# Batches grouped on the chip into tiles of two adapters at most, with A beside the gate weights

## The edit

A plan is made on the chip during layer 0: VectorE counts the adapters of the 128 batches and gives every batch a place, so that each of the 32 tiles holds batches of at most two adapters. Layer 0 stores by batch, and tiles load, and write out, four batches by number. The gathered A of the two adapters is kept in 64 columns in front of W gate in one tile of memory, so it takes part in the first product of gate; its 16 ranks for gate and up, in high and low parts, for two adapters fill 128 rows of one turned operand. TensorE turns it, and one matmul a block multiplies it with B. The order in TensorE's queue is now first block of gate and up, first half of down, the turn, second half of down, then the low rank parts. Tile 0 is loaded once all of layer 0 is stored.

```diff
-DW = D + BPT * R1
+NA = 2
+AW = NA * 2 * R1
+DW = D + NA * R1
+PCH = BATCH // NCH
...
-    x1_dram = scratch("x1_scratch", (D, TOK))
+    x1_dram = scratch("x1_scratch", (BATCH, P, KD * SEQ))
...
+            def gather_a(two):
+                for j, e in enumerate(two):
+                    sp.dma_start(wg[:, :, 2 * R1 * j:2 * R1 * j + 2 * R1].bitcast(F32),
+                                 a_dram[bass.ds(e, 1)].rearrange("e p (k c) -> (e p) k c", c=2 * R1)).then_inc(a_landed, 16)
...
             def load_tile(i):
-                pool.wait_ge(xt_turned, i)
-                pool.dma_start(xt_in[:], x1_v[:, :, bass.ds(i * P, P)]).then_inc(xt_landed, 16)
+                four = batches(i)
+                after(pool, xt_turned, i)
+                for q, b in enumerate(four):
+                    pool.dma_start(xt_in[:, q].rearrange("p k t -> p (k t)"),
+                                   x1_dram[bass.ds(b, 1)].rearrange("b p c -> (b p) c")).then_inc(xt_landed, 16)
...
+            pool.wait_ge(batch_landed, 16)
+            pool.wait_ge(x1_stored, 16 * NCH)
+            load_tile(0)
...
+            PLAN = {1: plan_counts, 2: plan_sums, 3: plan_bins, 5: plan_batches}
...
+                if c in PLAN:
+                    PLAN[c]()
...
+            def own_t(i, s):
...
+                nc.vector.tensor_tensor(t_own[:].rearrange("p a g r -> p a (g r)"),
+                                        gate_ps[s][:, 0:AW].rearrange("p (a c) -> p a c", a=NA),
+                                        mine.unsqueeze(2).to_broadcast([P, NA, 2 * R1]), ALU.mult).then_inc(t_masked, 1)
+                dve.wait_ge(t_masked, i + 1)
+                for a in range(NA):
+                    twice = t_own[:, a].unsqueeze(3).to_broadcast([P, 2, R1, 2])
+                    nc.vector.tensor_copy(t_rep[:, :, a, 0], twice).then_inc(t_hi_done, 1)
+                dve.wait_ge(t_hi_done, NA * (i + 1))
+                for a in range(NA):
+                    twice = t_own[:, a].unsqueeze(3).to_broadcast([P, 2, R1, 2])
+                    lo(t_rep[:, :, a, 1], twice, t_rep[:, :, a, 0], t_lo_done)
+
+            def take_t(i):
                 dve.wait_ge(t_turned, i + 1)
-                after(dve, up_summed, NB * i)
-                nc.vector.tensor_copy(st[:, 0], t_diag[:]).then_inc(t_hi_done, 1)
-                dve.wait_ge(t_hi_done, i + 1)
-                lo(st[:, 1], t_diag[:], st[:, 0], t_lo_done)
+                nc.vector.tensor_copy(st[:].rearrange("p g c -> p (g c)"), turned_ps[:, 0:2 * P]).then_inc(st_done, 1)
...
             def slot(i, s, at):
                 if has(at, 0):
-                    turn_t(i)
+                    own_t(i, s)
                 if has(at, 1):
                     tile_lo(i + 1, 1 - s)
+                if has(at, 0):
+                    take_t(i)
...
                 if at >= 2:
-                    turn_td(i - 2, last_ps if at == NT + 1 else down_ps)
+                    own_td(i - 2, last_ps if at == NT + 1 else down_ps)
...
-            def low_rank(i, s):
...
-                for k in range(KD):
-                    ranks = a_sb[:, :, 4 * R1 * k:4 * R1 * (k + 1)]
-                    for part in range(2):
-                        mm = nc.tensor.matmul(t_ps, xs[s][part][:, k], ranks, start=(k == 0 and part == 0),
-                                              stop=(k == KD - 1 and part == 1), skip_group_check=True)
-                mm.then_inc(t_summed, 1)
-
-            def wide(i, s, fb, g, summed):
+            def base(i, s, fb, g):
+
+                at = AW + 2 * FO[fb] + g * FN[fb]
+                first = 0 if fb == 0 and g == 0 else at
+                cols = slice(first, at + FN[fb])
...
+            def turn_t(i):
+                pe.wait_ge(t_lo_done, NA * (i + 1))
+                for g in range(2):
+                    mm = nc.tensor.transpose(turned_ps[:, g * P:g * P + P],
+                                             t_rep[:, g].rearrange("p a h r two -> p (a h r two)").bitcast(F32), ident[:])
+                mm.then_inc(t_turned, 1)
...
                 if has(at, 0):
-                    low_rank(i, s)
+                    pe.wait_ge(a_landed, 16 * NA * (i + 1))
+                    pe.wait_ge(xs_lo_done, i + 1)
+                    after(pe, silu_done, NB * i - 1)
+                    base(i, s, 0, 0).then_inc(t_summed, 1)
+                    after(pe, h1_done, NB * i - 1)
+                    base(i, s, 0, 1)
                 if 2 <= at <= NT:
...
-                    down(i - 2, down_ps)
+                    down(i - 2, 0, NF // 2)
                 if has(at, 0):
-                    for fb in range(NB):
-                        after(pe, silu_done, NB * i + fb - 1)
-                        wide(i, s, fb, 0, gate_summed)
+                    turn_t(i)
+                if 2 <= at <= NT:
+                    down(i - 2, NF // 2, NF)
+                if has(at, 0):
+                    pe.wait_ge(st_done, i + 1)
+                    rank_part(i, s, 0, 0, gate_summed)
+                    rank_part(i, s, 0, 1, up_summed)
+                    for fb in range(1, NB):
...
+                        after(pe, silu_done, NB * i + fb - 1)
+                        base(i, s, fb, 0)
+                        rank_part(i, s, fb, 0, gate_summed)
+                        if fb == 1 and at >= 2:
+                            turn_td(i - 2)
                         after(pe, h1_done, NB * i + fb - 1)
-                        wide(i, s, fb, 1, up_summed)
-                        if fb == 0 and at >= 2:
+                        base(i, s, fb, 1)
+                        rank_part(i, s, fb, 1, up_summed)
+                        if fb == 1 and at >= 2:
                             low_rank_out(i - 2, down_ps, bd_sb, bd_landed, 64 * (i - 2) + 64)
```

More of the change, by code:

```diff
@@ L126, in build @@
         first_use.close()
-        y_out = sb("y_out", [P, KD, N], where=only0)
+        y_out = sb("y_out", [P, PCH, KD, SEQ], where=only0)
         h_sb = sb("h_sb", [P, N], where=only0)
@@ L156, in build @@
         s_sb = [sb(f"s_sb{s}", [P, N]) for s in range(2)]
-        res = sb("res", [P, BPT, P])
-        last_hi, last_lo = (wg_hi[:, k, 0:NF * P].rearrange("p (f c) -> p f c", f=NF) for k in range(2))
+        last_hi, last_lo = (wg[:, k, 0:NF * P].rearrange("p (f c) -> p f c", f=NF) for k in range(2))
         last_res = s_sb[0][:]
@@ L260, in store_piece, with store_x1 @@
                     sp.dma_start(rows, src.rearrange("p (two c) -> p two c", two=2)[:, :, 0:2 * FN[fb]]).then_inc(done, 16)
+            def store_x1(c):
+                sp.dma_start(x1_dram[c * PCH:(c + 1) * PCH].rearrange("b p c -> p b c"),
+                             y_out[:].rearrange("p b k t -> p b (k t)")).then_inc(x1_stored, 16)
             def adapters(i):
-                return [sp.value_load(adapter_sb[0:1, bass.ds(i * BPT + b, 1)], min_val=0, max_val=E1 - 1) for b in range(BPT)]
@@ new lines, in gather_a, with gather_b @@
+            def gather_a(two):
+                for j, e in enumerate(two):
+                    sp.dma_start(wg[:, :, 2 * R1 * j:2 * R1 * j + 2 * R1].bitcast(F32),
+                                 a_dram[bass.ds(e, 1)].rearrange("e p (k c) -> (e p) k c", c=2 * R1)).then_inc(a_landed, 16)
+            def gather_b(two, fb):
+                for j, e in enumerate(two):
+                    for h in range(2):
+                        at = 2 * R1 * (2 * j + h)
+                        sp.dma_start(b_sb[at:at + 2 * R1, 2 * FO[fb]:2 * FO[fb] + 2 * FN[fb]].bitcast(F32),
+                                     b_dram[fb][bass.ds(e * (2 * R1), 2 * R1)]).then_inc(b_landed[fb], 16)
@@ new lines, in gather_adn, with gather_bd @@
+            def gather_adn(two):
+                for j, e in enumerate(two):
+                    sp.dma_start(adn_sb[:, j].bitcast(F32),
+                                 adn_dram[bass.ds(e, 1)].rearrange("e p c -> (e p) c")).then_inc(adn_landed, 16)
+            def gather_bd(two, to=bd_sb, done=bd_landed):
+                for j, e in enumerate(two):
+                    for h in range(2):
+                        at = 2 * R1 * (2 * j + h)
+                        sp.dma_start(to[at:at + 2 * R1].bitcast(F32), bd_dram[bass.ds(e * (2 * R1), 2 * R1)]).then_inc(done, 16)
@@ L307, in _ @@
+                if c == 4:
+                    sp.wait_ge(batch_done, 1)
+                    sp.dma_start(batch_dram, batch_col[:]).then_inc(batch_stored, 16)
+                    sp.wait_ge(batch_stored, 16)
+                    sp.dma_start(batch_sb[:], batch_dram.rearrange("b c -> c b")).then_inc(batch_landed, 16)
+            sp.wait_ge(named_landed, 16)
             for s in range(2):
                 sp.wait_ge(parts_stored[s], 16 * stored_all(s))
[L309 to L310 removed]
+            two = adapters(0)
@@ L320, in slot @@
             def slot(i, s, at):
                 if has(at, 1):
-                    named = adapters(i + 1)
+                    two = adapters(i + 1)
                     sp.wait_ge(t_summed, i + 1)
```

(99 more changed lines are left out.)

314 lines of the change are left out of this document (203 added, 111 removed).

## What the kernel has to compute

```python
# layer 1: x (128, 32, 512), F = 1376, adapters of rank 16, idx (128,) drawn from 2..6
def lora_add(base, inp, A, B):
    Ab = A[layer_idx][lora_indices]
    Bb = B[layer_idx][lora_indices]
    t = jnp.einsum('bri,bni->bnr', Ab, inp)
    return base + jnp.einsum('bor,bnr->bno', Bb, t) * SCALE
gate = lora_add(jnp.einsum('bnh,fh->bnf', x, W_gate), x, A_gate, B_gate)
up = lora_add(jnp.einsum('bnh,fh->bnf', x, W_up), x, A_up, B_up)
act = jax.nn.silu(gate) * up
down = lora_add(jnp.einsum('bnf,hf->bnh', act, W_down), act, A_down, B_down)
...
x = x + _L0_cond_ref(x, itok_B_0_7, ...)
x = x + _L1_cond_ref(x, ..., itok_B_2_6, 0)
```

## Where the time went without the edit

| what | before |
|---|---|
| time, median of 3 | 1069.2 us (1067.06 to 1071.24) |
| the profiled execution: time, span | 1068.29 us, 1066.7 us |
| PE busy | 1047.6 us (98%), 5888 matmuls |
| DVE, ACT, POOL busy | 497.7, 222.5, 148.4 us |
| 0 to 163.4 us (layer 0): PE busy, granted clock | 157.86 us, 1.00 |
| 187.43 to 199 us (around tile 1): PE busy, granted clock | 5.68 of 11.57 us, 0.70 |
| 226 to 1040 us: PE busy, granted clock | 814.00 of 814.00 us, 1.00 |
| 1040 to 1066.7 us: PE busy, granted clock | 20.89 of 26.70 us, 0.97 |
| chain that ended last | PE 94%, DMA 2%, DVE 1% |
| DMA | 217.86 MB, 117951 packets, 204 GB/s |

### One profiled run, no edit

One profiled execution on the slowest core, in us unless ns is written; L12 is line 12 of the kernel. 1 busy time (PEld: TensorE's weight loads), 2 busy tenths in 40 slices (PEclk: granted clock), 3 DMA queues, 4 the chain that ended last, 5 costly groups with the idle time before them and its releaser, 6 DMA issues.

```text
span 1066.7 us, 18815 instructions
## 1 busy us (share of the span) xinstructions
PE 1047.6 (98%) x5888; PEld 947.4 (89%) x5888; DVE 497.7 (47%) x1130; ACT 222.5 (21%) x299; POOL 148.4 (14%) x268
## 2 busy tenths in 40 slices
PE   7999999799999999999999999999999999999997
PEld 5888888699999999999999999999999999999997
DVE  5777745544444444444444444444444444444433
ACT  4433422211111111111111111111111111111111
POOL 2110001111111111111111111111111111111110
PEclk9999999899999999999999999999999999999999
DMA  8788768666666667766666666666666766667663
GB/s 275 251 297 307 253 212 267 189 195 204 204 204 200 191 189 202 203 199 191 196 194 199 192 192 187 194 193 192 196 188 200 203 193 187 191 194 203 194 169 82
DMA packets 117951, 217.86 MB, mean 204 GB/s; under 512 B 21025, under 2 KB 75810, under 8 KB 117538
## 3 DMA queue, kind: packets, MB, share of 16 engines
q1 hardware_dynamic: 77250, 124.73, 39.4%
q10 hardware_dynamic: 25632, 46.15, 14.5%
q0 software_dynamic: 15040, 46.61, 13.7%
HBM read 157.52 MB, written 59.90 MB: 204 GB/s over the span
## 4 chain that ended last, share of the span: by engine, by line
PE 94%; DMA 2%; DVE 1%; ACTq 1%; issue 0%; ACT 0%; SPq 0%; DVEq 0%; POOL 0%
PE acc L929 25%; PE rot L839 8%; PE rot L840 8%; PE rot L841 8%; PE acc L839 7%; PE acc L841 7%; PE acc L840 7%; PE aux L839 4%; PE aux L840 4%; PE aux L841 4%; PE rot L904 3%; PE rot L920 2%; PE rot L919 2%; PE aux L919 1%; PE aux L920 1%; PE acc L920 1%
## 5 line engine op out<-in xcount | busy, mean ns | idle before, releaser
L929 PE MATMUL acc<-wd,z_hi 128*128 128x288 f32 x1364 | 237.0, 296 | 0.0
L929 PEld LDWEIGHTS acc<-wd,z_hi 128*128 128x128 f32 x1364 | 200.2, 189 | 0.1
L929 PE MATMUL acc<-wd,z_lo 128*128 128x288 f32 x682 | 145.8, 295 | 0.0
L839 PE MATMUL rot<-wg_hi,xs_hi 128*128 128x384 f32 (+2 forms) x384 | 142.5, 371 | 0.9 <-ACT s_sb L511 0.9
L841 PE MATMUL rot<-wg_hi,xs_lo 128*128 128x384 f32 (+2 forms) x384 | 141.9, 370 | 0.0
L840 PE MATMUL rot<-wg_lo,xs_hi 128*128 128x384 f32 (+2 forms) x384 | 141.9, 369 | 0.0
L929 PEld LDWEIGHTS acc<-wd,z_lo 128*128 128x128 f32 x682 | 110.0, 189 | 0.0
L765 DVE TENSOR_TENSOR s_sb<-s_sb,acc 128x512 f32<-128x512 f32 (+2 forms) x48 | 30.3, 631 | 168.7 <-PE acc L920 168.7
L765 DVE TENSOR_TENSOR s_sb<-s_sb,rot 128x384 f32<-128x384 f32 (+2 forms) x48 | 30.3, 632 | 167.9 <-PE rot L920 167.2
L482 ACT CAST xs_hi<-xt_in 128x512 fp32r<-128x512 f32 x31 | 19.2, 621 | 313.2 <-issue 286.8
L396 POOL DMA_DIRECT2D xt_scratch<-yx x32 | 18.0, 562 | 465.0 <-DVE yx L656 465.0
(11 more groups left out here) (157 smaller groups left out, 1721.9 us busy)
## 6 DMA issues: line engine op xcount, KB each, us to landing
adn_sb<-adn_scratch SPq DMA_DIRECT2D x128, 176.0 KB, 3.8
act_scratch<-y ACTq DMA_DIRECT2D x31, 704.0 KB, 3.9
z<-act_scratch ACTq DMA_DIRECT2D x124, 176.0 KB, 4.5
a_sb<-a_scratch SPq DMA_DIRECT2D x128, 128.0 KB, 4.6
b_sb<-b_scratch SPq DMA_DIRECT2D x128, 128.0 KB, 3.0
b_sb<-b_scratch SPq DMA_DIRECT2D x128, 120.0 KB, 2.4
b_sb<-b_scratch SPq DMA_DIRECT2D x128, 96.0 KB, 2.2
x_scratch<-y_out SPq DMA_DIRECT2D x8, 1024.0 KB, 5.3
```

Of the source, the lines that this page charges most:

```text
L839: nc.tensor.matmul(out, wh, xh, start=first, stop=False, skip_group_check=True)
L929: mm = nc.tensor.matmul(banks[h], part[:, f], wd[:, w, h * DH:(h + 1) * DH], start=(f == 0 and part is z_hi and w == 0), stop=False, skip_ ...
```

## A guess before measuring

TensorE, busy all 814 us from 226 to 1040 us, was taken as the bound. From 1069 us, less 66 for the tiles, plus 20 for the start and 2 for the plan, came 1025 us, range 1008 to 1047.

## On the chip

New time over old: 0.9674, so faster.

The changed kernel took 1034.31 us (median of 4 runs, 1033.23 to 1034.56) against 1068.78 us before, a ratio of 0.9674 with an interval of 0.9653 to 0.9695: 34.5 us or 3.3% less.

What follows compares the result with a forecast made beforehand.

Steps and rivals of the forecast that it cites:

- TensorE's issued work in the steady tiles: Tiles of layer 1: columns streamed and matmuls issued set a tile's time; net 2.1 us less a tile, 66 us over 32.
- The three transposes: Each tile: three added transposes of 128 columns on TensorE, estimated at 0.15 us each.
- No new wait in the steady tiles: Steady loop: turned rows are wanted about 13 us into the tile, the next cast starts at 7.7 us; no wait added.
- the way to a loss: Every tile: A's 128-byte pieces delay the next cast by 6 us, TensorE waits about 3 us; 1115 us, slower 0.05.
- The start: From layer 0's end through tiles 0 and 1: gets worse, about 20 us more, net of 5.9 us waited before.
- idle TensorE between the layers: Before tile 0, which needs every batch of layer 0 stored before it is loaded: TensorE idles about 14 us.
- waits of 4 and 8 us in tiles 0 and 1: Tiles 0 and 1: turned rows wait behind the next tile's split, uncovered by a down product; about 4 and 8 us.
- 2 us for a lower clock: After the idle time between the layers: TensorE restarts at a lower clock, about 2 us more.
- the plan's price in layer 0: Layer 0: the plan's some sixty small VectorE operations may stall gating for 2 us; DMA of the same bytes falls.
- The end: Last tiles: no term of their own; the net 2.1 us a tile was counted over all 32 tiles.

## Review

### Why the prediction was close, and where it missed

The kernel was forecast at 1025 us and took 1034.3, within the range, with the gain forecast at 44 us and measured at 34.5. That it came so near is in part luck: layer 0 cost 11.7 us more than forecast, the way from it to tile 2 about 3 and the end 2, and the 29 steady tiles gave some 5 us more than the 61 forecast for them, which hid part of that.

**The main cause, TensorE's issued work in the steady tiles, was right.** TensorE was busy for the whole steady stretch in both kernels, and each of 29 tiles got 2.29 us shorter (27.70 to 25.41), 66.3 us together. Forecast were 2.1 us a tile, from a price of 0.417 ns a column and 13 ns a matmul. With each low rank matmul of gate and up issued twice a tile took 1.24 us more, against 1.22 by that price; with the saved bytes gathered again a tile stayed at 25.43 us. So the gain is the dropped passes, not less traffic.

**A term of it was mis-sized.** The three transposes that a tile now needs were estimated at 0.15 us each, a figure that no row of the kernel before gives; by the price for the other matmuls 128 columns make 0.07 us. Two took 0.14 us in TensorE's queue, 0.07 each, and with it the sum is 2.32 us, near the measured 2.29: 2.85 for the passes and columns dropped, less 0.32 for A's 64 columns and 0.21 for the transposes. As an instruction one lasts 0.27 us in the trace, most of it beside the matmuls that follow. The Trainium skill, in TensorE: Matmul & The Clock Gate, Part 4: PE-mode transpose, has some 275 ns for one transpose inside a kernel; the duration in this trace agrees with it, and what a tile pays is the spacing of 0.07 us.

**No new wait in the steady tiles was right, and the way to a loss did not come about.** The fear was that A, landing in pieces of 128 bytes, delays the next tile's cast by 6 us. The cast began 8.1 us into a tile against 7.7 before.

**The start was right in kind and nearly in size.** Forecast were about 14 us of idle TensorE between the layers (14.8 measured), waits of 4 and 8 us in tiles 0 and 1 (5.8 and 5.1), and 2 us for a lower clock. The clock cost more: for 4.8 us after the first of the two waits the granted clock was 0.50, and over the whole start TensorE was busy for 40.5 us, where the price by columns and matmuls says 32.8; in the kernel before it was 39.8 against 36.2. By this estimate the clock took some 4 us more than before. The terms of the forecast add up to 22.1 us and were put down as 20; less the gain forecast for the two tiles that is 16 to 18, and the stretch up to tile 2 got 18.6 us longer. Taking the turned rows ahead of the next tile's split in these two tiles alone brought the kernel to 1022.2 us and that stretch from 66.2 to 55.7 us, so that order cost some 10 us. Of the 14.8 us, some 3.6 lie between the landing of layer 0's last store (by the chain of waits 5.09 us after its issue at 177.81) and the issue of tile 0's loads at 186.49; GpSimd reads four batch numbers there. That this reading is what takes the time was not tried.

**The step that failed is the plan's price in layer 0.** It was put at 2 us for VectorE's small operations; of DMA the forecast said only that it falls, as the bytes did (217.86 to 198.10 MB), and the plan's own stores had no price. Layer 0 grew by 13.65 us (by 11.0 to 14.9 in the four kernels profiled with this layer 0). TensorE waited only 1.0 us there for gates and 0.8 us for the gated rows, which is the part that VectorE's steps can have. One wait of 6.4 us was for a load of activations, and for 4.2 us after it the granted clock was 0.52; from the cast of the chunk before to that of this chunk it took 28.2 us against 19.4 in the kernel before, which is 8.8 of the 13.65. That load came late for the plan's four stores, about 1.4 KB in pieces of 4 to 16 bytes, which took 9.1 to 12.1 us to land: the queue stood still for them, and the load went out at 103.6 us, before at 89.3. With only the queue's wait for them moved, the kernel took 1026.7 us, 7.7 less; the load went out 11 us earlier, but took 19.5 us to land in place of 11.8, and layer 0 ended at 174.1 us, against 174.4 to 178.3 with the wait in place. With the stores issued twice as well, the kernel took 1033.4 us and the load 24.4 us. So the prediction looked at a plan's operations and bytes and left out its small pieces, which delay a load that the next chunk needs.

How they delay it stays open. With the stores on the scalar engine's queue, beside the moved wait, TensorE's wait was 0.2 us and layer 0 ended at 169.4, but the stores also went out 4 to 6 us earlier, the load still took 13.9 us against 7.5 in the kernel before, and the time of 1025.2 us is not clear of the 1026.7. The last 6 us of layer 0's growth (169.4 against 163.4) are not settled either: 2.2 of them lie in the first chunk, which was level with the kernel before in another run with the same work there; 3.6 lie in the next four chunks, for which the trace names 1.7 and 1.0 us of waits for VectorE.

**The end was expected to get shorter and did not.** From the first product of tile 31 on it took 52.36 us against 52.47: what TensorE saved there went into a wait of 2.5 us for the last tile's split, 0.6 before.

### What to carry to other kernels

Where one engine is busy for a whole stretch, price a change there by that engine's issued work, from the spacing of starts; bytes added back in the steady tiles cost nothing here (25.43 us a tile against 25.41). At the borders of such a stretch price the order of the queues: a step put behind the next tile's work made no wait in the steady loop and cost some 10 us in the first two tiles, where nothing covers it. A plan made on the chip can cost more by its tiny stores than by its arithmetic: here TensorE waited 1.8 us for VectorE in layer 0 and 6.4 us for a load that stood behind such stores. Let no load that is soon needed wait for them; moving that wait gave 7.7 us.

### What the runs showed of the hardware that was not expected

Stores of 0.1 to 0.5 KB out of a few columns, in pieces of 4 to 16 bytes, took 9.1 to 12.1 us to land, though a whole chunk's store of 1024 KB took 5.8 us as a median. With the queue's wait for them moved, a 1024 KB load issued behind them on the same queue took 19.5 us, and 24.4 behind twice as many; the same load took 7.5 us in the kernel before. In the stretch behind its issue, from 92.3 to 101.5 us, the DMA engines moved 137 GB/s at full share, and with twice as many stores 85 GB/s from 91.2 to 102.0 us; from 89 to 100 us of the kernel before it was 329 GB/s at a share of 0.94. With the stores on the scalar engine's queue and issued 4 to 6 us earlier the load took 13.9 us. The Trainium skill, in DMA: Bandwidth & Descriptors, section Issuing engines are not separate DMA queues, says that transfers begun by different engines run on the same 16 DMA engines, and that starting them on several saves only the small time of issuing. By the same page's section Queues, rings and completion order a DMA engine takes the descriptors of one queue in order and goes round between the queues. The run with the other queue does not show which of the two it was here, as the stores were early in it too: the slow stretch, 76 GB/s at a share of 0.92, lay from 86.1 to 93.5 us, before the load was issued at 94.02.
